# Record scatters of 128 lanes instead of 125, and the expert shares from the two largest logits

## The chip, the core and the metric

The kernel is one program on one core of a Trainium2 chip. The time is the device time of one execution in microseconds. The engines are named as the profile names them: PE (TensorE; PEld are its weight loads), DVE (VectorE), ACT (ScalarE), POOL (GpSimd) and SP (SyncE, which only issues DMAs here). Each engine works through its own instructions in order and waits on semaphores for the others.

## The reference

A graph network of two layers over 12500 nodes of 256 values and 212500 edges. Each layer adds a sum over edges (`_L0_gnn_ref`, `_L1_gnn_ref`) and a linear attention to the nodes; the first layer then adds a mixture of 8 experts, the second a slice attention. What the change touches is the mixture's choice of experts, and the list of edges that the second layer reads sorted by their other end.

```python
# the mixture, for every node
logits = tokens @ router_w.T                     # 8 logits
probs = softmax(logits)
rw, re = top_k(probs, 2)
rw = rw / maximum(rw.sum(-1), 1e-12)             # two shares that sum to 1
combine = zeros((N, 8)).at[arange(N)[:, None], re].set(rw)
out = tokens
for e in range(8):
    out = out + combine[:, e] * (gelu(tokens @ w1[e] + b1[e]) @ w2[e] + b2[e])

# the second layer's sum over edges
messages = edge_vals[:, None] * (seq @ W.T)[edge_col]
out = relu(segment_sum(messages, edge_row) + bias)
```

## The kernel before

The nodes are 100 tiles of 125 rows. `whole` runs one stage after the other: records of the edges, the first layer's sums, `finish_layer0`, the second layer's plan and sums, the slice attention, the output. The change lies in `finish_layer0`, which works on pairs of tiles (`TE = 2`, 50 pairs).

`finish_layer0` is a pipeline over pairs. In `run(i, ...)` all engines go through the same 32 slots. In the slots the experts of pair i are worked through (`chunk`: two "up" products and two "down" products for each of 8 experts, gelu on ACT between them, `expert_sum` on DVE behind them). The same slots carry the "front" of pair i+1 (normalize the input, graph product, query, mixer, the tokens, the router's logits, the shares) and the "back" of pair i-1 (normalize the result, store it, keys and context). Two runs form one turn of a loop (`eng.Fori` in `pipeline`, L1383); the first and last runs stand outside it.

What sets the order around the change:

- **POOL** takes the four rstds of a run (variance plus epsilon, L1450; power, L1453) and the record scatters. A pair has RPP = 34 scatters (1700 rows of records over 50 pairs). Their place in POOL's queue is written out by `shares = [0, RPP // 4, RPP * 5 // 12, RPP // 2, RPP]`: rstd of the result of the pair before (LN_X2), 8 scatters, rstd of the graph product (LN_H), 6 scatters, rstd of the mixer (LN_MIX), 3 scatters, rstd of the tokens (LN_X1), 17 scatters. One scatter (L1468) takes one record of 3 words from each of 125 partitions and writes it to the row of `sorted_recs` that `pos` names for it; DMAs move the data, POOL writes their descriptors.
- **SP** loads `rec` and `pos` of the pair (L1427, L1428) behind `share_done`, and stores the results of the pair before (L1433, L1434).
- **DVE** does the router in slots 27 and 28: `router(range(0, 3))` and `router(range(3, 16))`, 16 steps for each of the two tiles, each step waiting on `r_chain` for the one before. Steps 0 to 2 keep the logits, find the largest and negate it. Steps 3 to 5 make the softmax from ACT's exponentials, 6 and 7 find the two best probabilities and their places, 8 casts the places, 9 to 12 divide by their sum, 13 and 14 put the two shares on their places (`pick`), 15 adds the two (`fin_comb`, L1708).
- **PE** transposes the shares in slots 30 and 31 (L2021, `turn_gates`); between the two stands the last down product, which needs `expert_sum(6, 1)`, and that stands on DVE behind the router. In the next run's slots 0 and 1, `second_bias` (L1918) adds the experts' second bias through `add_b2` (L1544) on DVE; slot 3 on DVE (`back_rows`, L1556) waits for POOL's rstd LN_X2.
- **ACT** does the router's exponential (L1829) with an ACT table load ahead of it, because gelu runs before and after.

Of the kernel before, what the change touches and what calls it, by code (L numbers as in the profile page):

```python
# [17 lines left out]
I32 = mybir.dt.int32  # L18
# [7 lines left out]
LANES = 128  # L26
TABLE_ROWS = 12544
# [1254 lines left out]
def finish_layer0(nc, k):  # L1282
# [11 lines left out]
    with ExitStack() as ctx:  # L1294
# [28 lines left out]
        expl = sb("exp_logit", [P, TE, NE])  # L1323
# [14 lines left out]
        rec = sb("rec", [P, 2, RPP, 3], I32)  # L1338
        pos = sb("pos", [P, 2, RPP], I32)
# [50 lines left out]
        def _(eng):  # L1390
# [24 lines left out]
            def run(i, n, turn, front=True, moe=True, back=True):  # L1415
                f, b = (i + 1 if moe else i), i - 1
                if front:
                    for j in range(TE):
                        if moe:

                            eng.wait_ge(S.h_chain, f * 10 - 1 + j)
                        eng.dma_start(x[:, j, :], k.x[bass.ds(f * (P * TE) + j * P, P), :]).then_inc(x_in[j], 16)
                if moe:

                    if not isinstance(i, int) or i > 0:
                        eng.wait_ge(S.share_done, i)
                    eng.dma_start(rec[:, n, :, :], k.rec_d[:, bass.ds(i * RPP, RPP), :]).then_inc(rec_in[n], 16)  # L1427
                    eng.dma_start(pos[:, n, :], k.pos_d[:, bass.ds(i * RPP, RPP)]).then_inc(rec_in[n], 16)  # L1428
                if back:
                    for j in range(TE):  # L1430
                        rows = bass.ds(b * (P * TE) + j * P, P)
                        eng.wait_ge(S.y_ready, b * TE + j + 1)
                        eng.dma_start(k.x2[rows, :], acc[:, 1 - n, j, :]).then_inc(out_done[j], 16)  # L1433
                        eng.dma_start(k.table1[rows, :], y[:, j, 0:D]).then_inc(out_done[j], 16)  # L1434
# [6 lines left out]
        def _(eng):  # L1441
            eng.memset(neg_half[:], -0.5).then_inc(S.power_ready, 1)
# [52 lines left out]
        def _(eng):  # L1495
# [29 lines left out]
            def run(i, n, turn, front=True, moe=True, back=True):  # L1525
# [132 lines left out]
                def router(steps):  # L1658
                    for step in steps:
                        for j in range(TE):  # L1660
                            t = f * TE + j
                            lj, ej, tj = logit[:, j, :], expl[:, j, :], top[:, j, :]
                            if step == 0:
                                eng.wait_ge(S.r_done, t + 1)
                                eng.tensor_copy(lj, ps_M[:, 0:NE]).then_inc(S.r_kept, 1)
                                continue
                            if step == 1:
                                eng.wait_ge(S.r_kept, t + 1)
                                eng.nop(nofuse=True)
                                ins = eng.max(tj, lj)  # L1670
                            else:
                                eng.wait_ge(S.r_chain, f * 28 + (step - 1) * 2 - 1 + j)
                            if step == 3:
                                eng.wait_ge(S.r_exp, t + 1)
                            if step == 2:
                                ins = eng.tensor_scalar(gate[:, j, 0:1], tj[:, 0:1], -1.0, None, ALU.mult)
                            elif step == 3:
                                ins = eng.tensor_reduce(gate[:, j, 1:2], ej, AX.X, ALU.add)
                            elif step == 4:
                                ins = eng.reciprocal(gate[:, j, 2:3], gate[:, j, 1:2])  # L1680
                            elif step == 5:
                                ins = eng.tensor_scalar(ej, ej, gate[:, j, 2:3], None, ALU.mult)
                            elif step == 6:
                                eng.nop(nofuse=True)
                                ins = eng.max(tj, ej)
                            elif step == 7:

                                eng.nop(nofuse=True)
                                ins = eng.max_index(top_i[:, j, :], tj, ej)
                            elif step == 8:  # L1690
                                ins = eng.tensor_copy(top_f[:, j, :], top_i[:, j, 0:2])
                            elif step == 9:
                                ins = eng.tensor_tensor(gate[:, j, 3:4], tj[:, 0:1], tj[:, 1:2], ALU.add)
                            elif step == 10:
                                ins = eng.tensor_scalar(gate[:, j, 3:4], gate[:, j, 3:4], 1e-12, None, ALU.max)
                            elif step == 11:
                                ins = eng.reciprocal(gate[:, j, 3:4], gate[:, j, 3:4])
                            elif step == 12:
                                ins = eng.tensor_scalar(tj[:, 0:2], tj[:, 0:2], gate[:, j, 3:4], None, ALU.mult)
                            elif step == 13:  # L1700
                                ins = eng.tensor_scalar(pick[:, j, 0, :], k.lane[0:P, 0:NE], top_f[:, j, 0:1],
                                                        tj[:, 0:1], ALU.is_equal, ALU.mult)
                            elif step == 14:
                                ins = eng.tensor_scalar(pick[:, j, 1, :], k.lane[0:P, 0:NE], top_f[:, j, 1:2],
                                                        tj[:, 1:2], ALU.is_equal, ALU.mult)
                            elif step == 15:
                                eng.wait_ge(S.r_chain, f * 28 + 28)
                                eng.tensor_tensor(comb[:, fn, j, :], pick[:, j, 0, :], pick[:, j, 1, :], ALU.add)\  # L1708
                                   .then_inc(S.comb_ready, 1)
                                continue  # L1710
                            ins.then_inc(S.r_chain, 1)

                for slot in range(32):
# [14 lines left out]
                    if front:  # L1728
# [18 lines left out]
                        elif slot == 27:  # L1747
                            router(range(0, 3))
                        elif slot == 28:
                            router(range(3, 16))  # L1750
# [7 lines left out]
        def _(eng):  # L1758
            eng.sem_inc(S.up_kept, 2)

            def run(i, n, turn, front=True, moe=True, back=True):
# [64 lines left out]
                def exp_router(j):  # L1826
                    t = f * TE + j
                    eng.wait_ge(S.r_chain, f * 28 + 3 + j)
                    eng.activation(expl[:, j, :], logit[:, j, :], ACT.Exp, bias=gate[:, j, 0:1]).then_inc(S.r_exp, 1)  # L1829
# [8 lines left out]
                for slot in range(32):  # L1838
# [18 lines left out]
                    if front:  # L1857
# [6 lines left out]
                        elif slot == 27:  # L1864
                            exp_router(0)
                            exp_router(1)
# [1242 lines left out]
def whole(nc, **t):  # L3109
# [16 lines left out]
    with ExitStack() as ctx:  # L3126
# [13 lines left out]
        k.sorted_recs = nc.dram_tensor("sorted_recs", [E, 3], I32, kind="Internal").ap()  # L3140
        k.sorted_rows = k.sorted_recs.rearrange("(r e) f -> r (e f)", e=P)
# [78 lines left out]
```

## Time and profile before

| | |
|---|---|
| median of 3 runs | 11043.12 us (10995.18 to 11067.54) |
| the profiled execution | 11093.52 us, of which the span of the records is 11091.9 |
| mean granted TensorE clock | 0.801 of full speed |
| busy share of the span | PE 72%, PEld 53%, DVE 55%, ACT 15%, POOL 56% |

All times of the trace count from the start of the span. `finish_layer0` fills the span from about 3.8 to 6.85 ms. A line of the profile names the engine, the source line, the operation and the tiles it writes and reads (output<-input, buffer numbers left out). "Idle before" is how long the engine stood before an instruction, with what ended that; "issue" there means that the profile shows no other engine or DMA that it waited for. The granted clock is given as a share: 1.00 is 2.4 GHz, 0.50 is 1.2 GHz.

### The profile page before, as it was taken

What the parts mean: (1) busy time and instruction counts of PE and PEld (TensorE: products, weight loads), DVE (VectorE), ACT (ScalarE), POOL (GpSimd) and SP (SyncE); (2) the same over time, 40 slices, a digit from 0 to 9 for tenths busy, and PEclk for the clock granted to TensorE, in tenths of its full rate; (3) what the DMA queues carried; (4) which work ended last, traced back from release to release, by engine and by line L of the source; (5) the groups of instructions that cost most, each with busy time, mean ns of one, the idle gap of its engine ahead of it and who ended that gap; (6) DMA issues with size and microseconds to landing.
All of it is one profiled execution on the core that took longest, in us unless ns stands there. A gap on an engine that the chain in (4) does not pass through costs nothing. (4 is left out here: it accounts for less than half of the span.)

```text
span 11091.9 us, 140601 instructions
## 1 busy us (share of the span) xinstructions
PE 8015.4 (72%) x34023; PEld 5824.7 (53%) x34023; DVE 6113.2 (55%) x20171; ACT 1709.0 (15%) x3275; POOL 6207.9 (56%) x6432
## 2 busy tenths in 40 slices
PE   4826666666666688888888886677777777777779
PEld 3614444444444466666666664445555554554547
DVE  5735666666566555555555554455555555556752
ACT  0000000000000033333333332000010000001210
POOL 2225555555556477777777776556566565650002
PEclk7657777777777688888888887788888888888989
DMA  1042323232233211111111111323223232223336
GB/s 47 30 109 82 85 85 86 84 86 84 84 86 86 71 16 15 17 16 15 16 16 16 16 15 31 88 85 88 85 85 89 85 88 86 87 82 81 93 81 170
DMA packets 464054, 739.03 MB, mean 67 GB/s; under 512 B 145169, under 2 KB 317487, under 8 KB 463067
## 3 DMA queue, kind: packets, MB, share of 16 engines
q0 software_dynamic: 235408, 494.89, 17.5%
q1 hardware_dynamic: 214944, 224.70, 7.3%
q10 hardware_dynamic: 13240, 15.44, 0.5%
q14 instruction: 436, 3.57, 0.1%
q8 instruction: 26, 0.43, 0.0%
HBM read 624.32 MB, written 108.44 MB: 66 GB/s over the span
## 5 line engine op out<-in xcount | busy, mean ns | idle before, releaser
L893 POOL DMA_INDIRECT sum_gathered<-table,sum_idx x3600 | 3486.8, 969 | 2320.7 <-PE sum_agg_res L958 1134.7
L958 PE MATMUL sum_agg_res<-sum_gathered,sum_lay 125*125 125x256 f32 x7200 | 2470.9, 483 | 1107.3 <-DVE sum_lay L924 401.7
L958 PEld LDWEIGHTS sum_agg_res<-sum_gathered,sum_lay 125*125 125x125 f32 x7200 | 1556.2, 233 | 1768.6 <-DVE all_sums L943 955.7
L1468 POOL DMA_INDIRECT sorted_recs<-fin_rec,fin_pos x1700 | 2093.8, 1232 | 502.9 <-issue 497.7
L943 DVE TENSOR_TENSOR all_sums<-all_sums,sum_agg_res 125x256 f32 x3600 | 1510.3, 420 | 1566.6 <-PE sum_agg_res L958 815.9
L924 DVE TENSOR_SCALAR sum_lay<-all_lane,sum_dloc_now,sum_w_now 125x125 f32<-125x125 f32 x3612 | 1270.9, 352 | 21.5 <-DVE sum_xn_tiles L1075 11.4
L1899 PE MATMUL fin_ps_up<-fin_tokens_T,fin_w 128*128 128x250 f32 x3200 | 1015.1, 455 | 0.0
L1907 PE MATMUL fin_ps_dn<-fin_w,fin_hidden 128*125 128x256 f32 x3200 | 858.1, 403 | 10.1 <-issue 9.9
L1899 PEld LDWEIGHTS fin_ps_up<-fin_tokens_T,fin_w 128*128 128x128 f32 x3200 | 708.3, 235 | 168.7 <-issue 71.6
L1537 DVE SCALAR_TENSOR_TENSOR fin_acc<-fin_ps_dn,fin_comb,fin_acc 125x256 f32<-125x256 f32 x800 | 380.9, 481 | 604.1 <-PE fin_ps_dn L1907 546.2
L1907 PEld LDWEIGHTS fin_ps_dn<-fin_w,fin_hidden 128*125 128x125 f32 x3200 | 597.8, 196 | 126.6 <-issue 49.5
L1772 ACT ACTIVATE fin_hidden<-fin_ps_up,fin_b 128x250 f32<-128x250 f32 x800 | 375.6, 470 | 969.4 <-PE fin_ps_up L1899 836.4
L2419 PE MATMUL sum_ps_C<-sum_x_T,sum_w 128*128 128x500 f32 x800 | 407.6, 635 | 100.0 <-ACT sum_x_T L2346 100.0
L1058 DVE CUSTOM_DVE_ANT_0 sum_junk<-sum_src_hot,sum_ps_rank 125x100 f32<-125x100 bf16 x1700 | 335.7, 253 | 229.9 <-DMA plan_w_g<-in_edge_weight,plan_row_i 209.7
L1134 PE MATMUL sum_ps_rank<-sum_src_hot,sum_edges_after 125*125 125x100 bf16 x1700 | 209.0, 257 | 345.5 <-DVE sum_rank_now L1058 263.5
L1134 PEld LDWEIGHTS sum_ps_rank<-sum_src_hot,sum_edges_after 125*125 125x125 bf16 x1700 | 191.7, 172 | 447.6 <-DVE sum_rank_now L1058 317.1
L2428 PE MATMUL sum_ps_A<-sum_w,sum_low 128*125 128x256 f32 x1600 | 383.1, 382 | 29.2 <-issue 14.6
L1048 DVE TENSOR_TENSOR sum_src_hot<-sum_lane,steps_src_tile 125x400 bf16<-125x400 bf16 x425 | 242.9, 571 | 260.0 <-DMA plan_w_g<-in_edge_weight,plan_row_i 178.2
L2428 PEld LDWEIGHTS sum_ps_A<-sum_w,sum_low 128*125 128x125 f32 x1600 | 302.2, 190 | 158.8 <-issue 101.4
L2676 POOL TENSOR_SCALAR slices_var_eps<-slices_mean_var 125x2 f32<-125x2 f32 x50 | 11.0, 219 | 615.8 <-DVE slices_mean_var L2719 603.7
L2793 PE MATMUL slices_ps_acc<-slices_xn,slices_sw 125*128 125x257 f32 x800 | 231.1, 440 | 121.3 <-DVE slices_sw L2744 121.3
L1107 ACT COPY sum_xnT<-sum_ps_T 128x250 f32<-128x250 f32 x100 | 36.8, 368 | 1788.8 <-PE sum_ps_T L1153 1000.9
(487 smaller groups left out, 11070.0 us busy)
## 6 DMA issues: line engine op xcount, KB each, us to landing
sum_gathered<-table,sum_idx POOLq DMA_INDIRECT x3600
sorted_recs<-fin_rec,fin_pos POOLq DMA_INDIRECT x1700
slice_weights<-slices_sw SPq DMA_DIRECT2D x50, 480.0 KB
out_sw<-slice_weights SPq DMA_DIRECT2D x50, 480.0 KB
deg_x_tiles<-in_x SPq DMA_DIRECT2D x100, 125.0 KB
sum_x_tiles<-in_x SPq DMA_DIRECT2D x100, 125.0 KB
fin_x<-in_x SPq DMA_DIRECT2D x100, 125.0 KB
x<-fin_acc SPq DMA_DIRECT2D x100, 125.0 KB
```

Source lines behind the costliest of these rows:

```text
L893: eng.indirect_dma_start(out=self.rows[:, s % self.RING, :], out_offset=None, in_=self.table, in_offset=bass.IndirectOffsetOnAxis(ap=self. ...
L924: ins = eng.tensor_scalar(self.lay[:, g % 2, l, :], k.lane[0:P, 0:P], self.dl[:, s:s + 1], self.wl[:, s:s + 1], ALU.is_equal, ALU.mult)
L943: eng.tensor_tensor(sums, sums, res, ALU.add).then_inc(self.added, 1)
L958: eng.matmul(self.res[s % self.RES][:, 0, :], self.lay[:, g % 2, l, :], self.rows[0:P, s % self.RING, :], start=True, stop=True).then_inc( ...
L1134: mm = eng.matmul(ps_rank[:, q, :], upper[:], hot[:, slot(b), q, :], start=False, stop=False, skip_group_check=True)
L1468: eng.indirect_dma_start(out=k.sorted_recs, out_offset=bass.IndirectOffsetOnAxis(ap=pos[:, n, r:r + 1], axis=0), in_=rec[:, n, r, :], in_o ...
L1537: eng.scalar_tensor_tensor(out=acc[:, n, j, :], in0=ps_dn[j][:, :], scalar=comb[:, n, j, e:e + 1], in1=acc[:, n, j, :], op0=ALU.mult, op1= ...
L1772: eng.activation(hid[:, e % 2, c, :], ps_up[c][:, :], ACT.Gelu, bias=b1[:, c, e:e + 1])\
L1899: mm = eng.matmul(ps_up[c][:, :], w1[:, e, m, c * H2:(c + 1) * H2], xtT[:, n, m, :, :], start=(m == 0), stop=(m == 1))
L1907: mm = eng.matmul(ps_dn[j][:, :], hid[:, e % 2, m, j * P:(j + 1) * P], w2[:, e, m, :], start=(m == 0), stop=(m == 1))
L2419: mm = eng.matmul(ps_C[u % 2][:, 0:T], w1[:, m, u * 128:(u + 1) * 128], xT[:, m, :], start=(m == 0), stop=(m == 1))
L2428: mm = eng.matmul(ps_A[j // 2][0:P, (j % 2) * D:(j % 2 + 1) * D], hid[:, u % 2, j * P:(j + 1) * P], w2[:, u, :], start=(u == 0 and j % 2 = ...
```

## The change

Two edits in `finish_layer0`, and the table's length in `whole`.

The scatters take 128 partitions. `rec` and `pos` get 128 partitions; POOL fills the records with 0 once and gives the three lanes beyond 125 places of their own behind the table (two iotas); the loads fill the first 125 lanes as before, and SP's first load waits for POOL's three instructions. `sorted_recs` gets 208 spare rows; what reads it takes the first 212500.

The shares come from the two largest logits: with d = second - first, the exponential e of d, the shares are 1/(1+e) and e/(1+e). DVE's 32 operations a pair become 17 (the subtraction, the cast and the three of `shares` take both tiles at once), ACT's two exponentials become one. The order of slots stays: logits, maxima and the subtraction in slot 27, the rest in slot 28.

```diff
-        rec = sb("rec", [P, 2, RPP, 3], I32)
-        pos = sb("pos", [P, 2, RPP], I32)
+        rec = sb("rec", [LANES, 2, RPP, 3], I32)
+        pos = sb("pos", [LANES, 2, RPP], I32)
+        spare_lanes = sem("spare_lanes")
...
                     if not isinstance(i, int) or i > 0:
                         eng.wait_ge(S.share_done, i)
-                    eng.dma_start(rec[:, n, :, :], k.rec_d[:, bass.ds(i * RPP, RPP), :]).then_inc(rec_in[n], 16)
-                    eng.dma_start(pos[:, n, :], k.pos_d[:, bass.ds(i * RPP, RPP)]).then_inc(rec_in[n], 16)
+                    else:
+                        eng.wait_ge(spare_lanes, 3)
+                    eng.dma_start(rec[0:P, n, :, :], k.rec_d[:, bass.ds(i * RPP, RPP), :]).then_inc(rec_in[n], 16)
+                    eng.dma_start(pos[0:P, n, :], k.pos_d[:, bass.ds(i * RPP, RPP)]).then_inc(rec_in[n], 16)
...
         def _(eng):
+            eng.memset(rec[:, :, :, :], 0).then_inc(spare_lanes, 1)
+            for n in range(2):
+                eng.iota(pos[:, n, :], [[LANES - P, RPP]], base=P * k.ROWS + n * RPP * (LANES - P) - P,
+                         channel_multiplier=1).then_inc(spare_lanes, 1)
             eng.memset(neg_half[:], -0.5).then_inc(S.power_ready, 1)
...
-                def router(steps):
...
+                base = f * 13
+
+                def keep_logits():
+                    for j in range(TE):
+                        eng.wait_ge(S.r_done, f * TE + j + 1)
+                        eng.tensor_copy(logit[:, j, :], ps_M[:, 0:NE]).then_inc(S.r_kept, 1)
+
+                def two_best():
+                    for j in range(TE):
+                        eng.wait_ge(S.r_kept, f * TE + j + 1)
+                        eng.nop(nofuse=True)
+                        eng.max(top[:, j, :], logit[:, j, :]).then_inc(S.r_chain, 1)
+                    eng.wait_ge(S.r_chain, base + 2)
+                    eng.tensor_tensor(gate[:, :, 0], top[:, :, 1], top[:, :, 0], ALU.subtract).then_inc(S.r_chain, 1)
+
+                def best_places():
+                    for j in range(TE):
+                        eng.wait_ge(S.r_chain, base + 1 + j)
+                        eng.nop(nofuse=True)
+                        eng.max_index(top_i[:, j, :], top[:, j, :], logit[:, j, :]).then_inc(S.r_chain, 1)
+                    eng.wait_ge(S.r_chain, base + 5)
+                    eng.tensor_copy(top_f[:, :, :], top_i[:, :, 0:2]).then_inc(S.r_chain, 1)
+
+                def shares():
+
+                    eng.wait_ge(S.r_exp, f + 1)
+                    eng.tensor_scalar(gate[:, :, 2], gate[:, :, 1], 1.0, None, ALU.add).then_inc(S.r_chain, 1)
+                    eng.wait_ge(S.r_chain, base + 7)
+                    eng.reciprocal(gate[:, :, 2], gate[:, :, 2]).then_inc(S.r_chain, 1)
+                    eng.wait_ge(S.r_chain, base + 8)
+                    eng.tensor_tensor(gate[:, :, 3], gate[:, :, 1], gate[:, :, 2], ALU.mult).then_inc(S.r_chain, 1)
+
+                def combine():
+                    for rank in range(2):
                         for j in range(TE):
...
+                            eng.wait_ge(S.r_chain, base + 8 + rank)
+                            eng.tensor_scalar(pick[:, j, rank, :], k.lane[0:P, 0:NE], top_f[:, j, rank:rank + 1],
+                                              gate[:, j, 2 + rank:3 + rank], ALU.is_equal, ALU.mult)\
+                               .then_inc(S.r_chain, 1)
+                    for j in range(TE):
+                        eng.wait_ge(S.r_chain, base + 12 + j)
+                        eng.tensor_tensor(comb[:, fn, j, :], pick[:, j, 0, :], pick[:, j, 1, :], ALU.add)\
+                           .then_inc(S.comb_ready, 1)
...
                         elif slot == 27:
-                            router(range(0, 3))
+                            keep_logits()
+                            two_best()
                         elif slot == 28:
-                            router(range(3, 16))
+                            best_places()
+                            shares()
+                            combine()
...
-                def exp_router(j):
-                    t = f * TE + j
-                    eng.wait_ge(S.r_chain, f * 28 + 3 + j)
-                    eng.activation(expl[:, j, :], logit[:, j, :], ACT.Exp, bias=gate[:, j, 0:1]).then_inc(S.r_exp, 1)
+                def exp_router():
+                    eng.wait_ge(S.r_chain, f * 13 + 3)
+                    eng.activation(gate[:, :, 1], gate[:, :, 0], ACT.Exp).then_inc(S.r_exp, 1)
...
-        k.sorted_recs = nc.dram_tensor("sorted_recs", [E, 3], I32, kind="Internal").ap()
-        k.sorted_rows = k.sorted_recs.rearrange("(r e) f -> r (e f)", e=P)
+        k.sorted_recs = nc.dram_tensor("sorted_recs", [E + SPARE_RECS, 3], I32, kind="Internal").ap()
+        k.sorted_rows = k.sorted_recs[0:E, :].rearrange("(r e) f -> r (e f)", e=P)
```

## Rows read from the trace of the kernel before

**Rows 1.** The page's groups: line, tiles, count | busy us, mean ns | idle before.

```profile
L1468 POOL DMA_INDIRECT sorted_recs<-fin_rec,fin_pos x1700 | 2093.8, 1232 | 502.9 <-issue 497.7
```

**Rows 2.** Answers for single lines: count, ns min/median/max, first and last start.

```profile
L893 POOL DMA_INDIRECT sum_gathered<-table,sum_idx x3600: 940/946/1796, 795.5 to 9979.9; - x190
L1468 POOL DMA_INDIRECT sorted_recs<-fin_rec,fin_pos x1700: 1182/1187/3105, 3839.7 to 6825.6; - x189
L290 POOL DMA_INDIRECT plan_src_g<-in_src,plan_row_i x15: 978/978/1001, 85.0 to 139.0; - x15
L282 POOL DMA_INDIRECT plan_cut_i<-in_dst,plan_before_i x1: 2442/2442/2442, 66.5 to 66.5; - x1
```

**Rows 3.** Windows of two pairs: us, busy PE, PEld, DVE, ACT, POOL, PEclk.

```profile
4492.40:4554.00 61.60, 51.07 (x207) 39.08 (x207) 31.68 (x109) 22.48 (x44) 45.25 (x43) 0.83 0.12 16
4554.00:4612.00 58.00, 51.15 (x206) 39.25 (x206) 31.91 (x109) 22.49 (x44) 47.15 (x43) 0.85 0.13 16
```

**Rows 4.** POOL's timeline, both pairs' LN_MIX: start us, us, instruction, [idle before].

```profile
4533.73 0.22 POOL L1450 TENSOR_SCALAR fin_var_eps<-fin_mean_var 125x2 f32<-125x2 f32 x1 [5.53 <-DVE fin_mean_var L1522]
...
4591.67 0.24 POOL L1450 TENSOR_SCALAR fin_var_eps<-fin_mean_var 125x2 f32<-125x2 f32 x1
```

**Rows 5.** PE's timeline in the same two pairs: its stops over 1 us.

```profile
4541.70 0.40 PE L1954 MATMUL fin_ps_T<-all_ident,fin_tokens 125*128 125x125 f32 x2 [1.96 <-DVE fin_tokens L1651]
...
4553.98 0.37 PE L2021 MATMUL fin_ps_T<-all_ident,fin_comb 125*8 125x125 f32 x1 [3.92 <-DVE fin_comb L1708]
...
4612.05 0.37 PE L2021 MATMUL fin_ps_T<-all_ident,fin_comb 125*8 125x125 f32 x1 [4.12 <-DVE fin_comb L1708]
...
4621.70 1.21 PE L1918 MATMUL fin_ps_M<-fin_b,fin_comb_T 8*125 8x256 f32 x2 [3.72 <-DVE fin_acc L1544]
```

**Rows 6.** The waits of the stage: us in total, times, longest us.

```profile
PE fin_ps_T L2021 <- DVE fin_comb L1708: 194.9, 49, 5.2
```

**Rows 7.** DVE's timeline through the router, second part (slot 28).

```profile
4548.33 0.48 DVE L1537 SCALAR_TENSOR_TENSOR fin_acc<-fin_ps_dn,fin_comb,fin_acc 125x256 f32<-125x256 f32 x1 [0.31 <-PE fin_ps_dn L1907]
...
4550.57 0.09 DVE L1689 MATCH_VALUE_LOAD fin_top_i<-fin_top,fin_exp_logit 125x8 f32 x1
...
4550.93 0.68 DVE L1691 CAST fin_top_f<-fin_top_i 125x2 f32<-125x2 uint32 x2
4551.15 0.66 DVE L1693 TENSOR_TENSOR fin_gate<-fin_top 125x1 f32<-125x1 f32 x2
...
4552.44 0.67 DVE L1701 TENSOR_SCALAR fin_pick<-all_lane,fin_top_f,fin_top 125x8 f32<-125x8 f32 x2
...
4553.67 0.25 DVE L1708 TENSOR_TENSOR fin_comb<-fin_pick 125x8 f32<-125x8 f32 x2
```

**Rows 8.** DVE's timeline: a handing over, the last rstds, the loop's turn.

```profile
4560.83 0.50 DVE L1574 SCALAR_TENSOR_TENSOR fin_sum_self<-fin_xn,all_dinv,all_sums 125x256 f32<-125x256 f32 x1 [0.17 <-DVE fin_xn L1570]
...
4567.89 0.74 DVE L1556 TENSOR_SCALAR fin_next_norm<-fin_acc,fin_mean_var,fin_rstds 125x256 f32<-125x256 f32 x2 [5.99 <-POOL fin_rstds L1453]
4568.54 0.48 DVE L1537 SCALAR_TENSOR_TENSOR fin_acc<-fin_ps_dn,fin_comb,fin_acc 125x256 f32<-125x256 f32 x1
...
4618.34 0.75 DVE L1518 BATCH_NORM_STATS2 fin_stats<-fin_acc 125x6 f32<-125x256 f32 x2 [3.16 <-issue]
...
6827.97 0.74 DVE L1556 TENSOR_SCALAR fin_next_norm<-fin_acc,fin_mean_var,fin_rstds 125x256 f32<-125x256 f32 x2 [22.10 <-POOL fin_rstds L1453]
```

**Rows 9.** Windows: behind the tokens, and first and last of four behind comb.

```profile
4540.00:4544.00 4.00, 2.30 (x10) 1.91 (x11) 2.57 (x7) 0.65 (x2) 3.30 (x4) 0.82 0.07 3
4544.00:4548.00 4.00, 4.00 (x20) 3.58 (x19) 0.78 (x6) 1.51 (x4) 3.08 (x4) 0.76 0.09 2
...
4552.80:4556.20 3.40, 2.01 (x5) 1.37 (x6) 1.93 (x8) 0.25 (x1) 2.70 (x3) 0.50 0.08 2
...
4563.00:4566.40 3.40, 3.40 (x11) 2.82 (x11) 0.00 (x0) 1.32 (x3) 2.79 (x3) 0.50 0.07 2
```

**Rows 10.** The lines view by form, POOL: a small iota.

```profile
L276 POOL IOTA plan_step_of<- 120x15 f32 x2 | 0.3, 154 | 0.0
```

More of the change, by code:

```diff
@@ L26 @@
 LANES = 128
+SPARE_RECS = 208
 TABLE_ROWS = 12544
@@ L1322, in finish_layer0 @@
         logit = sb("logit", [P, TE, NE])
-        expl = sb("exp_logit", [P, TE, NE])
         top = sb("top", [P, TE, NE])
@@ L1656, in tokens @@
                            .then_inc(S.xt_added, 1)
-                def router(steps):
-                    for step in steps:
-                        for j in range(TE):
-                            t = f * TE + j
[L1662 to L1711, printed above, removed]
@@ L1824, in keep_tokens @@
                     eng.copy(xtT[:, fn, :, j, :], ps_T[:, 0:2, :]).then_inc(S.xT_kept, 1)
-                def exp_router(j):
-                    t = f * TE + j
-                    eng.wait_ge(S.r_chain, f * 28 + 3 + j)
-                    eng.activation(expl[:, j, :], logit[:, j, :], ACT.Exp, bias=gate[:, j, 0:1]).then_inc(S.r_exp, 1)
+                def exp_router():
+                    eng.wait_ge(S.r_chain, f * 13 + 3)
+                    eng.activation(gate[:, :, 1], gate[:, :, 0], ACT.Exp).then_inc(S.r_exp, 1)
                 def keep_gates(j):
@@ L1864, in run @@
                         elif slot == 27:
-                            exp_router(0)
-                            exp_router(1)
+                            exp_router()
                         elif slot == 30 or slot == 31:
```

## The prediction

> **What bounds the kernel now.** I read the page's groups first: the diff touches L1468 and lines 1655 to 1711, all in the stage of `finish_layer0`. The groups show what POOL pays there: 1700 scatters of 1232 ns, and some 0.30 us of issue before each (497.7 us in all) [rows 1]. The first and the last of them start at 3839.7 and 6825.6 us [rows 2], so the stage takes 2986 us, 59.7 for each of 50 pairs of tiles.
>
> The window view of two neighbouring pairs, cut where PE takes up the expert shares (L2021), shows that pairs alternate: 61.6 us, then 58.0 [rows 3]. PE is busy 51.1 us in both, POOL 45.3 and 47.2. With 0.30 us of issue for each of 34 scatters POOL's queue is occupied for some 55.5 and 57.4 us (estimates from these rows). Two engines stand close to the period, and the question is which one the other waits for.
>
> POOL's timeline answers for POOL: in the pair of 61.6 us it waits 5.53 us for DVE's statistics of the mixer (LN_MIX); in the pair of 58.0 us the same instruction waits for nothing [rows 4]. So over two pairs (119.6 us) POOL's queue needs about 114.1.
>
> PE's timeline answers for PE: it stops 1.96 us for the normalized tokens, 3.92 or 4.12 us for the shares (`fin_comb`, L1708), and in every second pair 3.72 us for `fin_acc` (L1544) [rows 5]. In the waits, the shares are late in 49 pairs, 194.9 us in all [rows 6]. DVE's timeline shows the reason of the 3.72: where its loop turns round, DVE stands for 3.16 us with no releaser before the next pair's first statistics [rows 8].
>
> Does POOL hold PE up too? DVE waits 5.99 us for the last rstd of a pair (L1556), because POOL issues 17 scatters ahead of it. But PE meanwhile works at the lower clock, and its first product of the next pair is ready (L1537, at 4568.54) as soon as DVE's two row operations are through [rows 8, 9]: POOL and PE arrive there within a few tenths of a microsecond. So the chain that sets the period is PE with DVE, and in every second pair POOL is level with it. The two edits take from one of the two each.
>
> **The scatters.** A scatter of 125 lanes has a median of 1187 ns [rows 2]. No row shows one of 128 lanes. Gathers show what the lane count does to the same instruction: 128 lanes (L893) 946 ns, 120 lanes (L290) 978, 101 lanes (L282) 2442 [rows 2]. More lanes are not dearer there. I take 946, the row with the same lanes; bytes do not seem to matter (the 120-lane gather moves 500 bytes a lane, the 128-lane one 1024). Bounds: below, 1187 (a scatter costs this in any shape: no gain); above, the nearest dearer row is the 101-lane gather (2442), but 128 lies far nearer to 120 lanes, so the slow end is 1.35 us, a tenth over the scatter's mean. A scatter saves 0.241 us, the 34 of a pair 8.2 us, the 17 between two rstds 4.1. The 0.30 us of issue stays. The tail that lifts the mean 45 ns over the median I leave as it is.
>
> The Trainium skill, "DMA: Bandwidth & Descriptors", section "Why a DMA increments its semaphore by 16 and not by 1", says that a transfer is spread over the largest number of engines up to 16 that divides the partition count: 5 for 125, 15 for 120, 1 for 101, 16 for 128. By that rule, a line in one over the engines through 2442 and 1187 ns gives 971 ns for 128 lanes (an estimate); the sum below would be about 1 us smaller. The trace agrees with the rule's order: 2442, 1187, 978, 946.
>
> The dummies write 36 bytes more a scatter and nothing waits for them. One memset and two iotas on POOL, like the iota of 154 ns [rows 10], are new ahead of the loop, and SP's first record load waits for them; behind it on SP stand only stores that are not due, and POOL itself waits for DVE there. I price them at nothing; uncovered they cost under 1 us, once.
>
> **The shares.** From DVE's timeline, behind `expert_sum` (4548.33 and 0.48 us, so 4548.81) [rows 7]: steps 3 to 6 (sum, reciprocal, product, second maximum, with a wait for ACT) end at 4550.57, 1.76 us; steps 9 to 12 run from 4551.15 to 4552.44, 1.29 us. Both go: 3.05 us. New on the chain are an addition, a reciprocal and a product, each once for both tiles and each waiting for the one before: 0.17 us of work as in the short operations at the end (half of 0.25 to 0.68, the short end) [rows 7] and 0.17 of handing over [rows 8], about 1.0 us. One cast in place of two saves 0.1. The subtraction stands in slot 27, where DVE waits for PE anyway; exp runs once instead of twice and is done before the places are found. So comb comes 3.05 - 1.0 + 0.1 = 2.1 us earlier; bounds 1.2 and 3.2, since these short operations are often stretched (the casts took 0.68, the first picks 0.67) [rows 7]. PE stands right behind: its wait of 3.92 us becomes 1.8.
>
> **The clock.** Behind the wait for comb the granted clock is at the lower of its two levels (1.2 of 2.4 GHz) in four windows, from 4552.8 to 4566.4 us; in these 13.6 us PE is busy about 11.9 [rows 9]. After the shorter wait of 1.96 us for the tokens the clock is lower too (0.82 and 0.76 over two windows of 4 us), which makes about 3.4 us at the lower level [rows 9]. A wait of 1.8 us is nearest to that row. At most half of 11.9, 6 us, can come back; at least nothing. Since PE then also waits for DVE (L1544), I take 1.5 us in the shorter pair, and 0.5 in the longer, where the 3.72 us at the loop's turn come next.
>
> **The sum.** Shorter pair: PE is 2.1 + 1.5 = 3.6 us earlier at the first product of the next pair; POOL's rstd comes 17 x 0.241 = 4.1 us earlier, so it does not hold it. Gain 3.6. Longer pair: 2.1 + 0.5 = 2.6; POOL had slack. A turn of two pairs gains 6.2 us, 24 turns 149. At the end the last rstd waits for POOL alone: DVE stands 22.10 us [rows 8], and the last 34 scatters are 8.2 us shorter. Sum 157 us. POOL's queue, 114.1 - 16.4 = 97.7 us a turn, bounds no more, against 113.4. The profiled execution took 11093.5 us (span 11091.9 and 1.6 around it), so 10936 on its scale; it was 0.46% over the median, and on the median's scale the time is 11043.1 x 0.9858 = 10887 us.
>
> **The rivals.**
> *A: the scatters are not shorter* (chance 0.17). The rows speak against it (1187 against 946), but that is scatter against gather [rows 2]. POOL stays at 114.1 us a turn, and the gain is at most 119.6 - 114.1 = 5.5 us a turn, 130 in all, less where POOL still waits for LN_MIX: 60 to 110 us, 10935 to 10985. (The section of the skill named above has an exception by which some copies of the software path use 16 engines whatever the count; if it held here, 125 lanes had nothing to gain. The rows of 125 and 101 lanes speak against it.)
> *B: more comes back than the wait* (0.10). The clock stays up behind comb, or DVE's stand at the loop's turn goes with 15 operations a pair fewer: 4 to 5 us a turn more, 110 us, so about 10775. For it: 3.16 us is the longest stand on DVE that no engine causes [rows 8]. Against it: the loop still turns.
> *C: PE's gain is lost to the next wait* (0.08). PE comes to the wait for L1544 sooner and stands there, and the clock falls as before. Against it: L1544 hangs on a DVE chain that starts earlier as well. Gain 0 to 60 us: about 11010.
> *D: slower, by the scatters* (0.07). 128 writes of 12 bytes could cost POOL more than 125; single scatters take up to 3105 ns [rows 2]. POOL has 5.5 us a turn for 68 scatters, so 0.08 us each is free; at 0.16 us more (1.35) the turn is 5.4 us longer, 130 us: 11175. Against it: neither 120 nor 128 lanes has a median over 978.
>
> **How the numbers follow.** The forecast has 0.58: 10830 to 10935, by the bounds of the shares (1.2 to 3.2) and of the clock. Predicted 10887. The range 10790 to 10980 takes in the forecast, nearly all of A and half of B, and leaves out the far half of B, most of C, and D: about 0.8 inside. Within 1% of 11043 (about what a measurement of this kernel can tell from no change) is 10933 to 11154: slower by over 1% is most of D, 0.06; the same is C, most of A and a little of the forecast, 0.28; faster is the rest, 0.66.
>
> **What would show it.** L1468 at a median near 946 ns (A and D fall); comb some 2.1 us earlier behind `expert_sum`, PE's wait for it near 1.8 us; DVE's wait for the last rstd of a pair not longer than before; POOL waiting for DVE in both pairs; fewer windows at the lower clock behind comb; pairs of about 54.5 and 59 us; the 3.16 us at the loop's turn still there; 22 us at the end down to about 14. The prediction is wrong if the pair is shortened by much less than PE's wait for comb is, or if pairs shrink while comb is no earlier.

## The result and the profile after

The changed kernel takes 11520.66 us (median of 10 runs, 11462.92 to 11544.77), the kernel before 11021.32 us beside it (10 runs): 1.0444 times as long, with a 95% interval of 1.0418 to 1.0471. The forecast was 10887 us with a range to 10980. The profiled execution of after took 11524.4 us with a span of 11522.8, 431 us more than the profiled execution of before, which was slower than its median. The stage of the change, from the first scatter to the last, takes 3414.5 us (3858.1 to 7272.6) in place of 2985.9: 428.6 us more. So between these two executions nearly all was lost there, 8.6 us for each of 50 pairs.

The line of the page that answers to [rows 1], and two whose idle time before them stands out (line, tiles, count | busy us, mean ns | idle before):

```profile
L1475 POOL DMA_INDIRECT sorted_recs<-fin_rec,fin_pos x1700 | 1714.1, 1008 | 496.8 <-issue 496.5
L1544 DVE SCALAR_TENSOR_TENSOR fin_acc<-fin_ps_dn,fin_comb,fin_acc 125x256 f32<-125x256 f32 x800 | 385.4, 482 | 1351.0 <-PE fin_ps_dn L1904 590.1
L1457 POOL TENSOR_SCALAR fin_var_eps<-fin_mean_var 125x2 f32<-125x2 f32 x200 | 44.9, 224 | 1069.3 <-DVE fin_mean_var L1529 1064.2
```

The scatters are shorter, as forecast: 1008 ns in the mean after 1232, 962 in the median after 1187 [rows 2]. POOL has 380 us less of them in a stage that is longer, and it waits 1064 us for DVE's statistics. The windows of two pairs, cut as in [rows 3] where PE takes up the shares (L2018 here):

```profile
4468.46:4537.87 69.41, 48.80 (x207) 37.03 (x207) 29.01 (x94) 22.26 (x43) 36.70 (x42) 0.83 0.05 12
4537.87:4609.37 71.50, 49.84 (x206) 37.83 (x207) 29.17 (x94) 22.27 (x43) 38.05 (x43) 0.81 0.05 13
```

The pairs take 69.4 and 71.5 us, and no engine has more to do than before: PE is busy about 49 to 50 us, DVE 29, POOL 37 to 38. So what was added is waiting and not work. From the waits of the stage (us in total, times, longest):

```profile
POOL fin_var_eps L1457 <- DVE fin_mean_var L1529: 964.8, 177, 14.9
...
ACT fin_comb_T L1834 <- remote: 586.0, 77, 14.9
DVE fin_acc L1544 <- PE fin_ps_dn L1904: 563.2, 235, 10.8
DVE fin_acc L1544 <- remote: 535.6, 100, 10.1
...
PE fin_ps_M L1915 <- DVE fin_acc L1551: 305.0, 39, 11.1
...
PE fin_ps_T L2018 <- DVE fin_comb L1706: 10.5, 14, 0.8
```

PE's wait for `fin_comb`, 194.9 us in [rows 6], is down to 10.5. New are waits that name no engine ("remote"), on instructions that need a product of PE. The timeline behind the shares shows what they are; here DVE, PE, ACT and POOL are put together in order of time:

```profile
4537.55 0.27 DVE L1706 TENSOR_TENSOR fin_comb<-fin_pick 125x8 f32<-125x8 f32 x2
...
4538.47 1.10 PE L1904 MATMUL fin_ps_dn<-fin_w,fin_hidden 128*125 128x256 f32 x4 [0.33 <-issue]
...
4542.88 1.21 PE L1915 MATMUL fin_ps_M<-fin_b,fin_comb_T 8*125 8x256 f32 x2
...
4544.02 2.04 PE L1896 MATMUL fin_ps_up<-fin_tokens_T,fin_w 128*128 128x250 f32 x4
...
4548.59 0.48 DVE L1544 SCALAR_TENSOR_TENSOR fin_acc<-fin_ps_dn,fin_comb,fin_acc 125x256 f32<-125x256 f32 x1 [7.27 <-remote]
...
4555.59 0.42 DVE L1551 TENSOR_TENSOR fin_acc<-fin_acc,fin_ps_M 125x256 f32<-125x256 f32 x1 [4.10 <-remote]
...
4556.06 1.21 PE L1915 MATMUL fin_ps_M<-fin_b,fin_comb_T 8*125 8x256 f32 x2 [10.01 <-DVE fin_acc L1551]
...
4561.76 0.96 POOL L1475 DMA_INDIRECT sorted_recs<-fin_rec,fin_pos  x1 [0.31 <-issue]
4562.73 1.28 ACT L1771 ACT_TABLE_LOAD   x1 [11.80 <-remote]
```

PE ends the last down product at 4539.57, and DVE, which waits for nothing else, takes it up at 4548.59: 9.0 us later. The second bias ends at 4544.09 and is taken up at 4555.59, 11.5 us later. The up product ends at 4546.06, and ACT's gelu (its table load first) starts at 4562.73, 16.7 us later. In the semaphore events of the trace the update that the waiting engine needs comes within 0.03 us (for ACT 0.09) of its start: the consumers are not slow, the update is late.

This can be counted. For every semaphore update of PE that the trace holds in a stage I took the time since the last end of a product that makes this update, and call it late when that is over 0.8 us. (Ends of products are modelled, so an end up to 0.3 us behind the update still counts as its product's. The lateness is a lower bound where the product has been repeated meanwhile. Scatter stages are counted from 90 us behind their first scatter.) In the scatter stage of before none of 2360 is late. After, 384 of 2324 are, 2013 us together and up to 20.6 us each. Updates of DVE, ACT and POOL are never late by this count, in either kernel.

### The profile page after: what moved, and what is told of

Its sections match the earlier page's. It is cut to its first block and busy times, and to the rows that moved or that the text cites. A ratio compares the mean times of both kernels' runs of the same rounds, so it can differ in the third digit from the quotient of the medians.

```text
span 11522.8 us, 138544 instructions
## 1 busy us (share of the span) xinstructions
PE 7965.6 (69%) x34023; PEld 5766.1 (50%) x34023; DVE 5970.9 (52%) x19421; ACT 1695.1 (15%) x3225; POOL 5848.5 (51%) x6435
## 5 line engine op out<-in xcount | busy, mean ns | idle before, releaser
L1475 POOL DMA_INDIRECT sorted_recs<-fin_rec,fin_pos x1700 | 1714.1, 1008 | 496.8 <-issue 496.5
L1544 DVE SCALAR_TENSOR_TENSOR fin_acc<-fin_ps_dn,fin_comb,fin_acc 125x256 f32<-125x256 f32 x800 | 385.4, 482 | 1351.0 <-PE fin_ps_dn L1904 590.1
L1896 PE MATMUL fin_ps_up<-fin_tokens_T,fin_w 128*128 128x250 f32 x3200 | 989.9, 444 | 76.3 <-ACT fin_hidden L1771 48.0
L1904 PE MATMUL fin_ps_dn<-fin_w,fin_hidden 128*125 128x256 f32 x3200 | 822.2, 390 | 38.6 <-DVE fin_acc L1544 23.3
L1896 PEld LDWEIGHTS fin_ps_up<-fin_tokens_T,fin_w 128*128 128x128 f32 x3200 | 680.3, 226 | 253.0 <-issue 107.4
L1457 POOL TENSOR_SCALAR fin_var_eps<-fin_mean_var 125x2 f32<-125x2 f32 x200 | 44.9, 224 | 1069.3 <-DVE fin_mean_var L1529 1064.2
L1915 PE MATMUL fin_ps_M<-fin_b,fin_comb_T 8*125 8x256 f32 x200 | 120.4, 702 | 390.4 <-DVE fin_acc L1551 306.6
```

Of the source, the lines that this page charges most:

```text
L1475: eng.indirect_dma_start(out=k.sorted_recs, out_offset=bass.IndirectOffsetOnAxis(ap=pos[:, n, r:r + 1], axis=0), in_=rec[:, n, r, :], in_o ...
L1544: eng.scalar_tensor_tensor(out=acc[:, n, j, :], in0=ps_dn[j][:, :], scalar=comb[:, n, j, e:e + 1], in1=acc[:, n, j, :], op0=ALU.mult, op1= ...
L1896: mm = eng.matmul(ps_up[c][:, :], w1[:, e, m, c * H2:(c + 1) * H2], xtT[:, n, m, :, :], start=(m == 0), stop=(m == 1))
L1904: mm = eng.matmul(ps_dn[j][:, :], hid[:, e % 2, m, j * P:(j + 1) * P], w2[:, e, m, :], start=(m == 0), stop=(m == 1))
```

## The experiments

The first question was which of the two edits does it, and what about it. Theory 1: scatters of 128 lanes as such. Theory 2: the new shares put PE's work where it collides. Theory 3: the pace at which scatters follow each other (1.266 us from start to start after, 1.492 before, medians). Later two more: E, the number of DMA engines that a scatter is spread over; L, more than 125 lanes.

**One edit alone.** e1_scatters is before with only the scatter edit, e2_router before with only the new shares.

> The scatters of 128 lanes alone, with the router as before. Theory 1 (while scatters of 128 lanes follow each other, PE's finished products reach DVE and ACT 4 to 10 us late behind the shares; the router has no part in it): slower than before by the loss of the whole change and the router's lost gain, 11500 to 11650 us, with waits of DVE, ACT and POOL that name no engine or PE long done, over 400 us in the stage. Theory 2 (the earlier shares put PE's work in a place where it collides, the scatters are harmless): 10900 to 11030 us, the scatters' part of the prediction, with no such waits.

Measured: 11618.65 us, 1.0527 (1.0469 to 1.0586). The scatters alone lose more than the whole change, as theory 1 expected, but mostly not by the waits that it expected. DVE's timeline through the old router, behind a run of scatters:

```profile
4537.91 0.16 DVE L1701 TENSOR_TENSOR fin_gate<-fin_top 125x1 f32<-125x1 f32 x1 [0.55 <-issue]
4539.29 0.26 DVE L1703 TENSOR_SCALAR fin_gate<-fin_gate 125x1 f32<-125x1 f32 x2 [1.22 <-issue]
4540.69 0.27 DVE L1705 RECIPROCAL fin_gate<-fin_gate 125x1 f32<-125x1 f32 x2 [1.14 <-issue]
4542.12 0.23 DVE L1707 TENSOR_SCALAR fin_top<-fin_top,fin_gate 125x2 f32<-125x2 f32 x1 [1.16 <-issue]
...
4549.82 0.17 DVE L1716 TENSOR_TENSOR fin_comb<-fin_pick 125x8 f32<-125x8 f32 x1 [1.22 <-issue]
```

Here it is less PE's updates (165 late, 507 us) than DVE itself: steps that took about 0.3 us each in [rows 7] now stand up to 1.4 us apart. The records of DVE's register operations (not counted as busy) show where: 525 of 5382 records of its sequencer take over 0.4 us, 375 us in all, and none does before. PE's wait for `fin_comb` grows to 553.1 us in all, and to 15.8 at the longest:

```profile
PE fin_ps_T L2029 <- DVE fin_comb L1716: 553.1, 47, 15.8
```

> The new shares alone, with scatters of 125 lanes as before. Theory 1: no late products; the shares' part of the prediction comes in: the wait of PE for them falls from 3.9 to under 1.8 us. POOL stays level with the period, 114.1 us a turn of two pairs, so at most 5.5 us a turn: 10900 to 10980 us. Theory 2 (the router is the cause): 11400 us or more, with the late products behind the shares as after the whole change.

Measured: 10999.35 us, 0.9971 (0.9950 to 0.9991); none of 2291 updates late. Theory 2 falls. The gain is 0.3%, and the time lies just above the range expected. The waits, first one of before and then two of e2, and e2's timeline of DVE show why:

```profile
DVE fin_next_norm L1556 <- POOL fin_rstds L1453: 206.6, 47, 7.5
```

```profile
DVE fin_next_norm L1555 <- POOL fin_rstds L1452: 460.5, 47, 12.2
...
PE fin_ps_T L2010 <- DVE fin_comb L1698: 35.3, 47, 0.8
```

```profile
4542.00 0.74 DVE L1555 TENSOR_SCALAR fin_next_norm<-fin_acc,fin_mean_var,fin_rstds 125x256 f32<-125x256 f32 x2 [10.59 <-POOL fin_rstds L1452]
```

PE's wait for the shares is down to 0.8 us, and what it gives DVE waits out behind POOL's 17 scatters: 460.5 us in all where before has 206.6, and 10.59 us where [rows 8] have 5.99. Its windows of two pairs, cut as above, take 57.7 and 57.1 us, the stage 2947.9:

```profile
4467.21:4524.87 57.66, 49.25 (x207) 38.13 (x207) 29.04 (x94) 22.22 (x43) 46.80 (x43) 0.88 0.13 16
4524.87:4581.98 57.11, 48.93 (x207) 38.06 (x207) 28.91 (x94) 22.22 (x43) 44.24 (x42) 0.91 0.13 16
```

**Lanes, engines, pace.** The next runs change lanes and pace. e3 has 126 lanes and one dummy. e5, e6 and e7 have the new shares, 121, 119 and 112 lanes without dummies in the pairs, and the other lanes' records in scatters of 100 lanes behind the last pair. e4 and e8 and the two runs p9 and p7 are the whole change with 1, 6, 9 and 7 small memsets behind each scatter:

```python
# e3                                   # e5, e6, e7 (LN = 121, 119, 112)
FILL = 126                             rec = sb("rec", [LN, 2, RPP, 3], I32)
rec = sb("rec", [FILL, 2, RPP, 3])     for r in range(REST):    # 17 * (P - LN), behind the pairs
                                           eng.indirect_dma_start(... rest_rec[:, r, :] ...)
# e4, e8, p9, p7, behind each scatter
for w in range(6):                     # 6, 9, 7; e4 has a single memset
    eng.memset(pace[:, r, w:w + 1], 0)
```

> Both edits, but 126 lanes and one dummy in place of 128 and three. Theory 1 as it stands says nothing on how many lanes it takes. If it is the spread of one scatter over all 16 engines: a scatter near 0.97 us and no late products, 10850 to 10950 us, faster than both. If it is the number of lanes or the shorter scatter as such: late products as after the whole change, 11400 to 11550 us. If 126 lanes are spread over fewer engines than 125, a scatter is longer than 1187 ns, and the time says nothing on the cause.

> The whole change, with one small memset of POOL behind each scatter, so that scatters follow each other every 1.45 to 1.55 us, as the scatters of 125 lanes did, in place of 1.26. Theory 3 (the pace at which scatters follow each other makes PE's products late): the late products go, and the time is that of new shares with POOL as busy as before, 10900 to 11000 us. Theory 1 (the scatters of 128 lanes as such): the late products stay, 11500 us or more.

> The new shares, and scatters of 121 lanes without dummies in the pairs; the records of the other 4 lanes follow behind the last pair in 68 scatters of 100 lanes, some 90 us more. 121 divides by 11. Theory E (a scatter spread over many DMA engines keeps PE's updates and sequencers waiting; the count of engines decides): a scatter near 1.05 us, and updates of PE late by over 0.8 us in a number between none (125 lanes) and the 371 of 2295 after the whole change; with many, over 11300 us. Theory L (125 lanes or fewer are harmless, more are not): none late, and pairs of 56 to 58 us, so 10900 to 11050 us with the 90 us at the end.

> The same with 119 lanes (7 times 17) and 102 scatters of 100 lanes behind the last pair, some 135 us more. Theory E: nearest to 125 lanes, few or no updates of PE late; a scatter between 1.05 and 1.19 us; 11000 to 11100 us with the 135 us at the end. Theory L: none late, the same time. If many are late here, the spread over engines does not grade it.

> The same with 112 lanes (16 times 7), fewer than the kernel before, and 221 scatters of 100 lanes behind the last pair, some 290 us more. This one tells E from L. Theory E: the scatter near 0.95 us, updates of PE late as with 128 lanes (over 250 of some 2300), 11600 us or more. Theory L: none late, about 11200 us, most of the difference at the end of the stage.

> The whole change with six small memsets of POOL behind each scatter, so that scatters of 128 lanes follow each other every 1.7 to 2.0 us instead of 1.26 (one memset had hidden in the gap between two scatters and left the pace as it was). Theory 3 (the pace decides): few or no late updates; POOL alone then sets pairs of about 65 us, 11300 to 11500 us, with POOL hardly waiting for DVE. Theory 1 (each scatter of 128 lanes does it): late updates stay above 200, POOL waits for DVE on top, over 11600 us.

> The whole change with nine memsets of POOL behind each scatter of 128 lanes, so that scatters follow each other every 1.50 us, as those of 125 lanes did (1.49). Theory 3 (the pace alone decides; neither lanes nor engines do): no update of PE later than 0.8 us (0 before, 348 at 1.38 us, 384 at 1.27 us), and the time of the new shares alone, 10950 to 11030 us. Theory 1 (scatters over 16 engines do it, the pace only grades it): updates still late, 50 to 300, and 11050 us or more.

> The same with seven memsets, a scatter every 1.42 us. Theory 3: few late updates, between 0 and 150, their sum under 250 us; whether the 0.07 us less for each scatter (2.4 us a pair) shows depends on them: 10900 to 11100 us. Theory 1: over 250 late updates, 11100 to 11200 us.

Measured, in order of the pace (median of one scatter, median from start to start, PE's late updates of all and their sum, time from the first to the last scatter of the pairs, ratio to before with its interval):

| run | lanes | one, ns | step, us | late | sum, us | stage, us | ratio |
|---|---|---|---|---|---|---|---|
| e2 | 125 | 1190 | 1.495 | 0 of 2291 | 0 | 2947.9 | 0.9971 (0.9950 to 0.9991) |
| before | 125 | 1187 | 1.492 | 0 of 2360 | 0 | 2985.9 | 1 |
| p9 | 128 | 962 | 1.465 | 149 of 2341 | 186 | 3042.7 | 1.0080 (1.0054 to 1.0107) |
| p7 | 128 | 958 | 1.405 | 330 of 2218 | 501 | 3069.7 | 1.0089 (1.0059 to 1.0120) |
| e6 | 119 | 1083 | 1.389 | 321 of 2066 | 614 | 2898.7 | 1.0064 (1.0039 to 1.0088) |
| e8 | 128 | 958 | 1.377 | 348 of 2187 | 683 | 3095.8 | 1.0111 (1.0080 to 1.0143) |
| e5 | 121 | 1012 | 1.318 | 446 of 2471 | 1799 | 3536.9 | 1.0608 (1.0571 to 1.0645) |
| e3 | 126 | 984 | 1.290 | 414 of 2348 | 1811 | 3410.0 | 1.0356 (1.0304 to 1.0408) |
| after | 128 | 962 | 1.266 | 384 of 2324 | 2013 | 3414.5 | 1.0444 (1.0418 to 1.0471) |
| e1 | 128 | 962 | 1.266 | 165 of 2292 | 507 | 3520.2 | 1.0527 (1.0469 to 1.0586) |
| e4 | 128 | 962 | 1.266 | 374 of 2370 | 2045 | 3448.0 | 1.0434 (1.0385 to 1.0483) |
| e7 | 112 | 945 | 1.250 | 391 of 2324 | 2042 | 3466.4 | 1.0690 (1.0653 to 1.0726) |

(e5, e6 and e7 spend another 115, 136 and 329 us on the scatters behind the last pair. For after, e5's expectation names 371 of 2295; by the count used here it is 384 of 2324.) In the runs with the new shares the sum of lateness follows the step almost without exception, from 0 at 1.49 us to 2000 at 1.25. e1, with the old router, is an exception: at 1.266 us it has 507 us of late updates and DVE's slow sequencer beside them. The sum doesn't follow the lanes: 112, fewer than before, are as bad as 128 (L falls). At about the same step, 119 lanes (7 times 17, and a scatter of 1083 ns) give 614 us and 128 lanes (958 ns) 683: if the spread over engines, which the durations differ by, graded it, these two would lie far apart (E falls; the trace doesn't show the engines themselves). e4 was no test of the pace: its one memset fitted into the 0.3 us between two scatters, the step stayed 1.266, and so did the time; it shows that an instruction in between changes nothing by itself. The steps of p9 and p7 came out 0.035 and 0.015 us shorter than meant, that of e8 1.377 in place of 1.7 to 2.0, and p9 kept 149 late updates where none was expected, so the effect ebbs out near 1.5 rather than ending sharply. Some lateness can be borne: e6's stage is the shortest of all, 49 us below e2's, though 321 updates are late by some 2 us each.

By what had been laid down, e8's 348 late updates, and both the late updates and the times of p9 and p7, are those of theory 1, "scatters over 16 engines do it, the pace only grades it". That the pace grades it is shown at 128 lanes, where the sum falls from 2045 over 683 and 501 to 186 as the step grows. That it takes the shape of the 128-lane scatter is not borne out: the scatters of 119, 121 and 126 lanes (1083, 1012 and 984 ns) bring late updates too. One thing no run has: scatters of 125 lanes closer than 1.49 us. With 1.187 us for one and 0.30 of issue they could not come closer, so whether they too would do it at a shorter step isn't shown.

That p9 and p7 are no faster than e2 looks like a cost of the memsets, as far as p9's POOL lines show:

```profile
L1476 POOL DMA_INDIRECT sorted_recs<-fin_rec,fin_pos x1700 | 1730.6, 1018 | 295.9 <-issue 251.9 <-DMA fin_pos<-pos_d 26.4
L1480 POOL MEMSET fin_pace<- 125x1 f32 x15300 | 604.1, 118 | 15.4 <-issue 7.6
...
L1458 POOL TENSOR_SCALAR fin_var_eps<-fin_mean_var 125x2 f32<-125x2 f32 x198 | 45.7, 231 | 193.5 <-DVE fin_mean_var L1532 147.5 <-issue 45.9
```

POOL waits only 147.5 us for DVE in the stage, so POOL is close to its bound; nine memsets also stand ahead of every rstd (0.35 us, four a pair, some 70 us in all), and 23 times POOL stands 2 us ahead of an rstd with no releaser (45.9 us), which it doesn't before. e6, with a step like p7's and no memsets, has a stage 171 us shorter than p7's, though with other lanes. That the late updates of p9 and p7 cost nothing beside the memsets isn't shown.

**The same effect elsewhere in the kernel before.** If the pace of scatters delays PE's updates, the gathers should too: they run at 1.25 us from start to start (0.95 and 0.30). They do. In the trace of before, between 900 and 3700 us, 692 of 2380 updates of PE are late, 2536 us in all. One case, of POOL, PE and DVE:

```profile
1993.82 0.40 PE L1126 MATMUL sum_ps_rank<-sum_src_hot,sum_edges_before 125*125 125x100 bf16 x4
...
2001.69 0.95 POOL L893 DMA_INDIRECT sum_gathered<-table,sum_idx  x1 [0.30 <-issue]
2003.47 0.26 DVE L1058 CUSTOM_DVE_ANT_0 sum_junk<-sum_src_hot,sum_ps_rank 125x100 f32<-125x100 bf16 x1 [8.24 <-DMA plan_w_g<-in_edge_weight,plan_row_i]
...
2004.33 0.66 PE L1134 MATMUL sum_ps_rank<-sum_src_hot,sum_edges_after 125*125 125x100 bf16 x4 [10.12 <-issue]
...
2014.80 1.10 POOL L893 DMA_INDIRECT sum_gathered<-table,sum_idx  x1 [12.17 <-PE sum_agg_res L958]
```

PE's product ends at 1994.22, its update comes at 2003.45, just after a run of gathers, and DVE starts at 2003.47 (the DMA named there is an inference of the profile; the instruction waits for PE's semaphore). PE's next product starts at 2004.33, after a stand of 10.12 us, and POOL's next gather at 2014.80, after 12.17. So I paced the gathers of e2, with nine and with seven memsets ahead of each:

```diff
             s = g * GRP + l
+            for w in range(9):
+                eng.memset(self.pace[:, s - half * hs, w:w + 1], 0)
             eng.indirect_dma_start(
```

> The new shares with scatters of 125 lanes, and in the two stages of sums over edges nine memsets of POOL ahead of each gather of 128 lanes (some 1.50 us from gather to gather in place of 1.25 where POOL doesn't wait). In the trace of the kernel before, these stages too show PE's updates late (692 of 2380 between 900 and 3700 us). Theory 3: it is the same effect, the late updates go, and the stages, which take 1.6 us a gather in the mean, do not get longer though POOL has more to do: 10500 to 11050 us. If the gathers' late updates have another cause, POOL's added work of 0.25 us on 3600 gathers lengthens the stages: 11200 us or more.

> As the run with nine memsets ahead of each gather (10594 us), but with seven: a gather about every 1.37 us in place of 1.44. With nine, POOL hardly waits in those stages any more, so the pace itself sets their length. Theory 3 says two things pull against each other: 0.07 us less on 3600 gathers is 250 us at most, 10350 us; and late updates come back as the pace nears that of before (334 with nine, 776 with none, in the first of the two stages). If the effect sets in gradually, as it did with the scatters, late updates are between 334 and 776 and the time between 10450 and 10700 us; if POOL's pace were all that counts, 10350 to 10420 us.

Measured: g9 10594.36 us, 0.9564 (0.9535 to 0.9593); g7 10574.90 us, 0.9507 (0.9480 to 0.9533). POOL's lines of the first of the two stages, before, in e2 and in g9:

```profile
L893 POOL DMA_INDIRECT sum_gathered<-table,sum_idx x1800 | 1730.8, 962 | 1220.0 <-PE sum_agg_res L958 572.6 <-issue 499.4 <-DMA table<-all_sums 142.7
```

```profile
L893 POOL DMA_INDIRECT sum_gathered<-table,sum_idx x1799 | 1737.1, 966 | 1196.5 <-PE sum_agg_res L958 538.3 <-issue 508.6 <-DMA table<-all_sums 145.2
```

```profile
L896 POOL DMA_INDIRECT sum_gathered<-table,sum_idx x1799 | 1731.2, 962 | 293.0 <-issue 249.5 <-PE sum_agg_res L961 5.1 <-DMA table<-all_sums 0.3
L895 POOL MEMSET sum_pace<- 125x1 f32 x16191 | 646.2, 118 | 43.1 <-issue 32.2 <-POOL sum_idx L882 5.2 <-DMA table<-all_sums 0.9
```

POOL has 646 us of memsets more, and its wait for PE falls from 572.6 us (538.3 in e2) to 5.1. The stage, from its first gather to its last, goes from 2962.4 us to 2734.9, the second from 3052.5 to 2840.9: 439 us in all. Against e2 (2946.5 and 3002.2), which differs from g9 by the pause alone, it is 373 us. Late updates fall from 713 (2605 us) to 334 (526 us) in the first, and from 376 (2100 us) to 76 (99 us) in the second (from 60 us behind the first gather); theory 3 had expected all of them to go. With seven memsets the median step is 1.381 us (1.438 with nine), late updates are 868 and 449, more than before (and in the first stage more than the 334 to 776 expected), but short (1938 and 1025 us), and the stages take 2758.7 and 2793.2. The two do not differ by much: the faster pace gives and the late updates take. Both are faster than before and than the changed kernel.

## Why the prediction was wrong

- *A scatter of 128 lanes, 946 ns in place of 1187*: right. 962 was measured, 0.225 us less in place of 0.241. Rival A falls. The Trainium skill, "DMA: Bandwidth & Descriptors", section "Why a DMA increments its semaphore by 16 and not by 1" (the largest number of engines up to 16 that divides the lanes), orders the new lane counts rightly (the trace doesn't show the engines). The line in one over the engines that the prediction drew through 101 and 125 lanes gives 971, 985, 1016 and 1097 ns for 16, 14, 11 and 7 engines (estimates); measured were 962 (128 lanes; 945 for 112), 984 (126), 1012 (121) and 1083 (119).
- *comb 2.1 us earlier*: right in kind, too small. From the end of `expert_sum` to the second `fin_comb` the median goes from 5.11 us to 1.95, in after and in e2: 3.16, at the upper bound of 3.2. The three new short operations cost less than 1.0 us: in after, reciprocal and product start 0.19 and 0.21 us behind the operation before. PE's wait for it became 0.8 us, not 1.8.
- *The clock comes back behind comb*: right, where nothing else goes wrong. In e2 the two windows have 0.88 and 0.91, where those of before have 0.83 and 0.85 [rows 3].
- *The scatters cost what they take on POOL*: the step that failed. The prediction priced a scatter by POOL's time alone ("more lanes are not dearer there") and let POOL issue them as fast as it could. A shorter scatter is also a denser one. At 1.266 us a step, against 1.492, PE's updates reach DVE and ACT late, 2013 us together and up to 20.6 us each, and the pairs that should have shrunk to 54.5 and 59 us grew to 69.4 and 71.5.
- *POOL and PE arrive together at the pair's end*: right, and it is why the shares alone gain little. Without shorter scatters, the 3.2 us that the shares save go into the wait behind POOL (10.59 us): e2 gains 0.3%, 29 us at the medians, of a forecast of 157 for both edits.
- *Rival D, slower by the scatters* (0.07) had the sign but not the mechanism: it let the scatters cost POOL more. They cost it less, and POOL waits 1064 us. None of the rivals had the late updates.
- *What would show it*: L1475 near 946 and comb 2.1 us earlier came; POOL waiting for DVE in both pairs came too, but because DVE was late. What told the two apart was the length of the pairs. DVE's stand of 22.10 us for the last rstd at the end is gone; in its place stands one of 31.84 us at L1544 that names no engine. The stand at the loop's turn is still there (L1525, 23 times, up to 2.8 us).

Could it have been seen? The evidence lay in the trace of before, outside the stage of the change: gathers of 128 lanes are the row from which the prediction took the price, and where they run, 692 of 2380 updates of PE are late and POOL waits up to 14.0 us for PE. Those waits of POOL look harmless by themselves, since POOL starts right behind PE's product; in the case shown above, the late update stands further back, where PE's own next product is held up. The price of the row was taken, not what stood around it.

What stays open is the path. The runs show that updates of PE, and at times register operations of DVE's and SP's sequencers, wait while indirect DMAs follow each other in less than about 1.5 us, and that neither lanes nor the duration of one nor an instruction in between grades it. The same section of the skill says that on the software path all 16 engines add to the semaphore whatever the shape; this would make a cost for each DMA that doesn't depend on lanes, as the step rule here does, but no run here varies it. Nor is it shown whether PE's update is held up or the last product itself: the profile models the ends of products. Why DVE's sequencer stalls in e1 (525 records over 0.4 us) and not in after (none), where PE's updates are late instead, is open too.

## What to carry to other kernels

When an instruction that issues indirect DMAs gets shorter, ask how close they then follow each other, and look in the same trace for a stage that already runs at that pace: what other engines wait for there belongs to its price. A wait that names no engine, or an engine long done, on a consumer of PE, in the midst of a run of indirect DMAs, is worth one experiment with a pause between them; here a step that was 0.13 to 0.19 us longer from gather to gather took 4 to 5% off the kernel's time (0.3% of it by the shares), though POOL had more to do. And a chain that is shortened gains only up to the next engine that is level with it: shares alone brought 0.3%.

## What the runs showed of the hardware

Indirect DMAs that POOL issues every 1.25 to 1.3 us delay semaphore updates of PE by up to 20.6 us (after); at 1.38 us they are late by some 2 us each (683 us on 348 in e8); at 1.49 us none is in the scatter stages of before, e2 and g9, and 6 of 2143 (7 us together) in that of g7. SP's sequencer is caught as well: 62 of 845 register operations over 0.4 us after, none before. A memset of one column on POOL adds some 0.03 us to the step once the gap between two DMAs is filled (1.377, 1.405 and 1.465 us with 6, 7 and 9), though its record says 118 ns.
